# VectorE's chain for the query norms, placed ahead of the third chunk's reciprocal instead of behind it

### Which function is being tuned?

```python
q = (ln(x, g_norm) @ Wq)                  # 16 heads of 64
k, v = split(ln(x, g_norm) @ Wkv)         # one head of keys and values, a null key in front
q = q / max(norm(q), 1e-12) * q_scale     # per row and head
k = k / max(norm(k), 1e-12) * k_scale
sim = 8 * q @ k.T + bias + mask           # 128 x 129 for each head
out = softmax(sim) @ v
y = ln(out @ Wout, g_out)
```

### Which lines change?

VectorE's stage `norms()` moves ahead of `invert(2, 1)` in every step of the attention loop. No instruction is added or removed, and the other engines' streams stay as they are.

```diff
                 scores(2)
                 invert(1, 1)
                 scores(3)
+                norms()
                 invert(2, 1)
-                norms()
                 if t == NB + 1:
                     scale_y(0)
```

### What did one profiled run look like?

How to read it: one execution, slowest core, us unless ns; L and a number is a source line. 1 busy time by engine, 2 the same in 40 slices (tenths; PEclk the granted TensorE clock), 3 DMA queues, 4 the chain that set the end, 5 groups by cost and what they waited for, 6 DMA issues and landing times.

```text
span 535.8 us, 9526 instructions
## 1 busy us (share of the span) xinstructions
PE 389.5 (73%) x2661; PEld 306.9 (57%) x2662; DVE 343.3 (64%) x1065; ACT 263.3 (49%) x889; POOL 275.1 (51%) x283
## 2 busy tenths in 40 slices
PE   0056748788888888888898887642893299999960
PEld 0055645466656566655566554442893298989950
DVE  3987676687777787777877777466452055555534
ACT  1125527656677566676566676313452044444420
POOL 4825735675577665586755663020477324344440
PEclk9999778799999999999999999875797599999995
DMA  6334590000000000000000000000011212211208
GB/s 204 92 86 131 139 163 1 1 2 1 0 2 1 1 0 2 1 1 2 1 0 2 2 0 2 1 1 0 25 51 55 55 38 59 60 50 50 59 11 235
DMA packets 32260, 21.25 MB, mean 40 GB/s; under 512 B 4288, under 2 KB 30938, under 8 KB 32222
## 3 DMA queue, kind: packets, MB, share of 16 engines
q1 hardware_dynamic: 24928, 14.23, 10.6%
q0 software_dynamic: 2240, 4.23, 2.4%
q10 hardware_dynamic: 5054, 2.33, 1.6%
HBM read 12.95 MB, written 8.21 MB: 39 GB/s over the span
## 4 chain that ended last, share of the span: by engine, by line
PE 34%; DVE 33%; ACT 17%; issue 8%; DMA 4%; POOL 2%; ACTq 1%; DVEq 0%; POOLq 0%
PE bank L1048 25%; ACT p_space L605 13%; PE bank L1045 9%; DVE norm_in L716 4%; DVE p_space L856 4%; DVE rn L713 3%; DVE norm_in L711 3%; ACT pT L624 3%; DVE low L860 2%; POOL sent_rows L494 2%; DVE norm_in L715 2%; DVE rn L717 2%; DMA xnT<-result_rows 1%; DVE stat L742 1%; DMA q_space<-in_L_cond_g_dram 1%
## 5 line engine op out<-in xcount | busy, mean ns | idle before, releaser
L605 ACT ACTIVATE p_space<-p_space,low 128x129 f32<-128x129 f32 x256 | 99.2, 390 | 44.0 <-DVE low L860 43.9
L461 POOL TENSOR_TENSOR p_space<-p_space,inv 128x516 f32<-128x516 f32 x64 | 67.1, 1048 | 93.4 <-DVE inv L868 93.4
L445 POOL TENSOR_TENSOR biasm_space<-bias,madd 128x516 f32<-128x516 f32 x64 | 76.0, 1189 | 3.1 <-issue 3.1
L1048 PE MATMUL bank<-KB,q_space 128*128 128x258 f32 x256 | 73.6, 411 | 2.4 <-DVE p_space L856 2.4
L856 DVE SCALAR_TENSOR_TENSOR p_space<-bank,rn,biasm_space 128x129 f32<-128x129 f32 x256 | 71.0, 340 | 4.2 <-DVE rn L717 2.8
L500 POOL DMA_INDIRECT result_rows<-oT_space,dest_ring x38 | 37.4, 983 | 61.8 <-DVE dest_ring L1028 58.8
L1048 PE MATMUL bank<-pT,V 128*64 128x256 f32 x256 | 42.7, 416 | 23.6 <-ACT pT L624 23.6
L1048 PEld LDWEIGHTS bank<-KB,q_space 128*128 128x128 f32 x256 | 45.2, 197 | 17.0 <-issue 11.3
L675 ACT ACTIVATE biasm_space<-bank 128x384 f32<-128x384 f32 x54 | 26.5, 492 | 56.2 <-PE bank L1045 56.2
L1045 PE MATMUL bank<-ident,p_space 128*128 128x128 f32 (+1 forms) x272 | 45.2, 287 | 4.3 <-POOL p_space L461 4.3
L605 ACT ACTIVATION_READ_ACCUMULATOR p_space<-p_space,low 128x1 f32 x256 | 48.1, 188 | 0.0
(11 more groups left out here) (203 smaller groups left out, 797.4 us busy)
## 6 DMA issues: line engine op xcount, KB each, us to landing
sent_rows<-fill_row SPq DMA_DIRECT2D x1, 2470.0 KB, 14.2
q_space<-sent_rows SPq DMA_DIRECT2D x38, 65.0 KB, 1.8
xs<-in_x_dram SPq DMA_DIRECT2D x4, 256.0 KB, 6.4
bias<-bias_rows SPq DMA_DIRECT2D x1, 1024.0 KB, 5.9
xn<-result_rows SPq DMA_DIRECT2D x4, 256.0 KB, 5.6
xnT<-result_rows ACTq DMA_DIRECT2D x4, 256.0 KB, 6.3
out_dram<-xs SPq DMA_DIRECT2D x4, 256.0 KB, 2.8
o_space<-in_L_ffn_rd_dram SPq DMA_DIRECT2D x5, 176.0 KB, 4.1
```

The lines of the kernel that those rows point to most:

```text
L445: nc.gpsimd.tensor_tensor(biasm[:, p, heads, :], bias[:, heads, :], madd[:, t:t + 1, :].to_broadcast([P, HC, KEYS]), ALU.add).then_inc(bia ...
L461: nc.gpsimd.tensor_tensor(v, v, spread(inv[:, b % 2, heads], KEYS), ALU.mult).then_inc(p_normed, 1)
L605: last = nc.scalar.activation(v, v, ACT.Exp, bias=low[:, b % 2, h:h + 1], accum_out=den[:, b % 2, h:h + 1])
L1048: return nc.tensor.matmul(out, a, b, start=start, stop=stop, skip_group_check=True)
```

### How long did it take before?

| | us |
|---|---|
| median of three runs (range) | 538.78 (538.06 to 539.21) |
| the profiled execution's own time | 537.68 |
| its span | 535.8 |
| TensorE matmul busy | 389.5 (73%) |
| VectorE busy | 343.3 (64%) |
| GpSimd busy | 275.1 (51%) |
| ScalarE busy | 263.3 (49%) |

### What happened to the run time?

New time over old: 0.9628, so faster.

The changed kernel took 518.0 us (median of four runs, 517.28 to 519.26), the kernel before 539.0 us (median of four, 538.06 to 539.97). The medians differ by 21 us (3.9%); the ratio estimated from the runs is 0.9628, with a 95% interval of 0.9601 to 0.9655. The profiled execution took 519.26 us, 18.4 us less than the profiled one of before; its span was 517.5 us, 18.3 us less. Over all profiles of this study the stretch ahead of the loop's step 2 alone ends between 86.2 and 89.2 us.

The account below looks back on a forecast made before the run. A dependence loop through the query-norm chain (`rn`) and TensorE in turn was taken as the bound. Gains of 15.2 + 2.8 + 0.5 = 18.5 us from the 538.78 us median gave 520.3 us, range 517.5 to 525.1.

Parts of the forecast that it names:

- rival 1: VectorE's norms chain: long links stay long although GpSimd is empty, port not the cause; 523.1 us, chance 0.05.
- Rival 2: TensorE: only `project` gains, 0.67 us a step, ScalarE being late for mix(1) by another wait; 527.3 us, chance 0.10.
- Rival 4: Whole loop: the change does nothing because `rn` did not set the end; 538.8 us, chance 0.02.
- Rival 3: GpSimd's queue: late reciprocal makes the squares late for sum_squares; slower, 550 us at 4 us late, chance 0.03.
- My point of decision: TensorE's sum_squares: late squares decide the new step from 1.9 us on and overtake the gain from 3.1 us on.
- the signs: Changed profile: step 15.1 us, L711 0.5 to 0.7 us, other links 0.18 us, GpSimd idle 2.3 us before norm_p(2).
- Steps 3 to 15: Attention loop, 13 like steps: TensorE's step falls from 16.30 to 15.13 us, gaining 1.17 us each, 15.2 us.
- Step 2: Attention loop: only the chain's stalls go, mix(2) at 99.9 instead of 102.73; gain 2.8 us, 1.3 at the lower clock.
- Step 16 and behind: Loop's end: mix(1)'s wait goes in step 16, 0.5 us; 0 behind, clock stretches moving a microsecond or so either way.
- the early start: VectorE's norms chain follows the maximum instead of the reciprocal, so L711 is due 2.1 us earlier.
- the quiet: GpSimd is empty after add_mask(3), about 2.3 us before norm_p(2), so the chain's later links run unheld.

Follow-up runs that it names:

- the quiet alone: Kernel before, order kept, with GpSimd's norm_p(2) also waiting for the end of the norms' chain: 518.06 us, ratio 0.9609.
- the run with the three additions: Changed kernel with three more GpSimd additions to a scratch tile while the norms' chain runs: 530.48 us, ratio 0.9834.

### Why was the prediction right?

**The mechanism held as written.** The long links are those beside GpSimd's instructions, and they vanish when it stands (rival 1 is out: no link of 1 us in the steps 3 to 15 of the changed kernel). The chain starts behind the maximum without a wait, ends ahead of `project`, and both of TensorE's waits that hang on it go; mix(2) keeps its distance of 3.36 us to mix(1). Rival 2 (only `project` gains) is out by the timeline. Rival 4 (no change) is out by the time. Rival 3 did not happen but is real: with the reciprocal behind scores(1), 4.1 us later by my estimate and 4.5 by the timeline (200.79, 5.94 us after TensorE's scores(0), against 1.48), the kernel was slower than before. My price for that, 550 us at 4 us, was met (549.72) partly by luck: the sum has each step pay for the missing cover alone, but the lower clock made some of the steps some 3 us longer, for which the sum has no term. My point of decision, 1.9 us of cover, was close: 2.05 us were free in steps 3 to 15, 3.4 us cost 0.7 us a step. Of the signs, GpSimd's 2.3 us ahead of norm_p(2) came as written (2.30); L711 came at 0.38 us, not 0.5 to 0.7, since the maximum ahead of it now starts with add_mask(3) (252.02 and 252.04) and no longer 0.15 us before it.

**The sum.** 18.5 us were forecast against the profiled execution and 18.4 came; but that it fits so closely is luck, since the errors of the terms cancel.

- Steps 3 to 15: 15.2 forecast, 17.0 measured. A step gained 1.31 us instead of 1.17. By the timelines, turn_p(1) to `project` went from 1.14 to 0.50 (0.64; I had 0.67), scores(2) to mix(1) from 1.65 to 1.07 (0.58; I had 0.50, taking the row's idle time), and `project` to scores(2) from 2.36 to 2.29, for which I had no term. The term was too small because it assumes that a block keeps its length when the wait ahead of it goes. Without the wait its first weight load overlaps the block before, and the next block starts sooner: with the wait, `project`'s first weight load starts at 258.42, 0.46 us after the transposes end; without it, in the changed kernel's step at 238.79, at 244.45, 0.27 us before they end. A row's idle time is then a lower bound of what the wait costs.
- Step 2: 2.8 forecast, 1.7 measured. The squares were where I put them (98.17, forecast 98.2), but I took the higher clock for what follows and named 1.3 us for the lower one. TensorE stood 1.69 us for mix(1) and 1.10 us for the squares; the granted clock was 0.50 from 98 to 101 us, and the same four matmuls took 2.09 us:

```profile
95.89 0.65 PE L1048 MATMUL bank<-pT,V 128*64 128x256 f32 x4 [1.69 <-ACT pT L624]
96.47 0.66 PE L1045 MATMUL bank<-ident,p_space 128*128 128x128 f32 x4
98.23 1.08 PE L1048 MATMUL bank<-sq,hsel 128*32 128x128 f32 x16 [1.10 <-POOL sq L453]
99.24 2.09 PE L1048 MATMUL bank<-KB,q_space 128*128 128x258 f32 x4
```

- Step 16 and behind: 0.5 forecast, 0.1 came up to the expert tiles, which then took 0.3 us more. From step 16's `project` to step 17's the gain is 0.6 us (18.41 us instead of 19.01), but the interval behind it is 0.55 us longer: the sixteen matmuls of `project` in step 17 took 2.08 us before and 2.62 us after. After, they start at 321.89 and the granted clock is 0.50 until 323 us; before, they start at 340.94 and it is 0.98 from 341 to 342. The uncertainty that I had put on the clock behind the loop was of this size.

The median came out 2.3 us below the forecast. I had carried the 1.1 us between the profiled execution and the median of before over to the new kernel; there the offset has the other sign (519.26 profiled, 518.0 median). Single executions spread more than that offset, so it should not have been carried. The median lies only 0.5 us above the lower end of the range.

**What was not foreseen.** I had priced the early start (2.1 us) and the quiet (2.3 us) as one sum of 4.4 us. The runs show that TensorE's two waits need only a part of it: the quiet alone gives all of the gain, one of the three stalls can come back for nothing, and in steps 3 and 4 of the run with the three additions even the early start alone was enough.

### What carries over to other kernels?

When small dependent VectorE instructions with two SBUF inputs show five or six times their shortest duration, lay them beside GpSimd's rows: if the ends coincide, as here, the chain is cheapest where GpSimd waits for something anyway, and a wait added to GpSimd can be worth more than its idle time costs. Moving an instruction behind such a chain delays everything that its consumer has queued; count that queue up to the first point at which another engine needs it (here six instructions, 2 us of cover), and look for the one step, such as the first after the ramp, in which that cover is missing. After a wait has gone, look again at which engine stands in front of ready work: here one swap on ScalarE gave another 8 us.

### What did the runs show of the hardware?

- A held link shows as a long instruction, not as a wait: L713 is recorded with 1.12 us instead of 0.17, and VectorE's busy time fell by 28.5 us in 13 steps with the same instructions. The Trainium skill, page "SBUF — State Buffer", section "Who interferes with whom", says that a VectorE instruction with two SBUF inputs contends with a GpSimd instruction that reads SBUF, and that `tensor_reduce` never does. The runs agree in both (links of 1.03 to 1.12 us beside GpSimd's work and 0.17 without it; the maxima took 0.69 us in either case).
- Where GpSimd pauses between two instructions, a single link slips through: in the run with three additions the second addition starts at 202.02, 0.07 us after the end of the first, and links of 1.11, 0.17, 1.06, 0.17 and 1.06 us followed each other. Where it does not pause, none does: in the kernel before add_mask(0) starts at 254.23, ahead of norm_p(2)'s end, and L711 and L713 are held one after the other.
- A wait on TensorE can cost more than its length. Waits of 1.13 us in every step left the granted clock at 1.00 (early start without the quiet). With the reciprocal behind scores(1), five waits of 1.71 to 1.83 us left it there too; of the eight of 1.95 to 2.22 us six were followed by 0.50, the one shown from 207 to 216 us, and two, of 2.20 and 2.21 us, were not. In step 2 of the changed kernel two waits of 1.69 and 1.10 us, 1.2 us of work between them, were followed by 0.50 as well. So waits of one length went both ways; what decides was not tried.
